# The order of P's transposes and the score matmuls in attention

## The chip, the cores and the metric

The kernel runs on one core of one Trainium2 chip. The metric is device time in microseconds for one execution of the whole program; lower is better.

## What is computed

One block of a model with gated cross-attention, for 8 sequences of 112 tokens (hidden size 512), each with 375 context rows:

```python
def _L0_xattn_ref(x, h_ctx_kv, ...):
    q, k, v = x @ wq, x @ wk, x @ wv               # 16 query heads, 4 kv heads, head size 128
    k_ctx, v_ctx = h_ctx_kv @ wk_ctx, h_ctx_kv @ wv_ctx
    # RMS norm of q, k, k_ctx; rotary embedding of q and k
    k_full = concatenate([k_ctx, k]); v_full = concatenate([v_ctx, v])   # 487 keys
    scores = einsum('blhd,bmhd->bhlm', q, k_full) * scale + mask
    probs = softmax(scores)
    out = einsum('bhlm,bmhd->blhd', probs, v_full)
    return out.reshape(B, L, NUM_HEADS * HEAD_DIM) @ wo

x = x + tanh(g_xattn[0]) * _L0_xattn_ref(_layernorm(x), ctx_2048, ...)
x = x + tanh(g_ffn[0]) * _L0_ffn_ref(_layernorm(x), ...)   # 8 experts, top 2, and a shared one
```

The change touches only the loop over heads in attention: scores, softmax, and P times V.

## The kernel before

Three stages run after one another: `self_projections` (Q, K and V of all tokens, to memory), `attention`, and the output projection with the feed-forward part. Each engine has its program written out by hand, and the engines meet only at semaphores. So the order on an engine is the order in which the code issues, and nothing reorders it.

Every fp32 product is made of three fp32r matmuls (`mm3`, lines 181 to 183): each operand is split into a high part, which ScalarE copies out, and a low part, which VectorE makes by subtraction.

**Attention** runs over 8 batches, in each over 4 groups (one kv head each), in each over 4 heads h. For one step (b, g, h) TensorE does:

- **S(h)**: the scores of head h of this group, one `mm3` of 112 x 488 into `sbank[h % 2]`. It waits for `exped`, the exponential of the head two before, which frees the bank. At h = 0 the step first waits for `qtlo`, the low part of this group's transposed Q.
- **P(h)**: `p_t`, four transposes (line 961) of the probabilities of head h of the group before, into `pbank[h % 2]`. It waits for `normed` (GpSimd has divided the row by its sum) and for `ptlo` of the head two before, which frees the bank.
- **pv(h)**: `pv_part`, a quarter of P times V of the group two before, one `mm3` of 128 x 448. At h = 0 it waits for `ptlo`: all four heads of that group must be split.
- **q**: at h = 1, `q_t`, four transposes of the next group's Q (line 916).

A table `pieces` puts work for the next batch behind certain steps: twelve matmuls of a projection of K ("k") or V ("v"), or four transposes of K ("t", line 951). Counting steps 0 to 15, TensorE has a "k" piece behind steps 2, 4 and 6, "v" behind 9, 11 and 13, and "t" behind 5, 7, 8 and 12. In the last batch there are no pieces. Steps 0, 1 and 2 have a "c" piece, which is GpSimd's alone.

The other engines, in the step of head h:

- ScalarE: at h = 3 the read of the finished `o_t` (`o_read`, which waits for pv(3) of this very group's steps), then `p_hi` of P(h) (line 783), at h = 2 `q_hi` (line 777), then the exponential of S(h) (line 806).
- VectorE: mask and row maximum of S(h) (line 877), at h = 0 and 2 the reciprocals of two row sums (line 870), the bias (line 886), `p_lo` of P(h) (line 860), at h = 2 `q_lo` (line 856), then the piece.
- GpSimd: at h = 0 and 2 `norm`, the division of two heads' rows (line 740), then the piece.

The order of P, S and pv in a step of TensorE before the change is: S(0), P(0), pv(0) at h = 0, and S(h), pv(h), P(h) at the others.

Of the kernel before, what the change touches and what calls it, by code (L numbers as in the profile page):

```python
# [99 lines left out]
def is_first(b, n=1):  # L100
    return isinstance(b, int) and b < n


def is_last(b):
    return isinstance(b, int) and b == B - 1
# [73 lines left out]
def mm3(nc, out, wh, wl, xh, xl, start, stop):  # L179

    nc.tensor.matmul(out, wh, xh, start=start, stop=False)  # L181
    nc.tensor.matmul(out, wh, xl, start=False, stop=False)  # L182
    return nc.tensor.matmul(out, wl, xh, start=False, stop=stop)  # L183
# [7 lines left out]
def keep_busy(nc, c, bank, n):  # L191


    for _ in range(n):
        nc.tensor.matmul(bank[:], c["identr"][:], c["identr"][:].unsqueeze(1).broadcast_to([128, 4, 128]), start=True, stop=True)
# [352 lines left out]
def attention(nc, io, scratch, banks, c, wch, wcl, tiles, wo, used, stored):  # L548
# [5 lines left out]
    with ExitStack() as ctx:  # L554
# [55 lines left out]
        def users_of(b):  # L610
            return users0 if is_first(b) else users

        def bank_of(b, piece):
            return mbank[users_of(b).index(piece) % 2]

        def schedule(eng, start, first_q, step, piece, tail):
            start()
            for p in users0[:7]:
                piece(0, 0, *p)
            first_q()  # L620
            for p in users0[7:]:
                piece(0, 0, *p)

            def batch(b, par, k):
                for g in range(NKV):
                    for h in range(REP):
                        step(b, par, k, g, h)
                        if not is_last(b):
                            for p in pieces.get(g * REP + h, []):
                                piece(b + 1, 1 - par, *p)  # L630

            over_batches(eng, batch)
            tail()

        def back(b, g, n):

            return b + (g - n) // NKV, (g - n) % NKV

        def exists(b, g):
            return not isinstance(b, int) or b >= 0  # L640

        with nc.Block() as block:
# [265 lines left out]
            @block.tensor  # L908
            def _(pe):
                def q_t(b, par, k, g):  # L910
                    pe.wait_ge(q_in[par], k * 16 + 16)
                    if not (is_first(b) and g == 0):
                        pe.wait_ge(qtlo, b * NKV + g)
                    for r in range(REP):
                        hh = g * REP + r
                        mm = nc.tensor.transpose(qbank[:, r * L:(r + 1) * L], q[par][:, hh * HD:(hh + 1) * HD], c["ident"][0:L, 0:L])
                    mm.then_inc(qtr, 1)

                def bank_read(b, kind, t):

                    if kind == "k":
                        pe.wait_ge(kscaled, b * NCT + t + 1)
                    elif kind == "v":
                        pe.wait_ge(vlo, b * NCT + t + 1)
                    else:
                        pe.wait_ge(ktlo, b * NKT + T_ORDER.index(t) + 1)

                def piece(b, par, kind, t):
                    if kind == "c":
                        return  # L930
                    use = users_of(b).index((kind, t))
                    bank = bank_of(b, (kind, t))
                    if use >= 2:
                        bank_read(b, *users_of(b)[use - 2])
                    elif not is_first(b):
                        bank_read(b - 1, *users[use - 2])
                    if kind in "kv":
                        pe.wait_ge(ctlo, b * NCT + t + 1)
                        i = 0 if kind == "k" else 1
                        for kt in range(KT):  # L940
                            mm = mm3(nc, bank[0:CR, :], ct[t][0][:, kt, :], ct[t][1][:, kt, :],
                                     wch[:, kt, i, :], wcl[:, kt, i, :], kt == 0, kt == KT - 1)
                        mm.then_inc(kproj if kind == "k" else vproj, 1)
                    else:
                        n = L if t == NCT else CR
                        if t == NCT:
                            pe.wait_ge(kself_in, b * 16 + 16)
                        else:
                            pe.wait_ge(kscaled, b * NCT + t + 1)
                        for h in range(NKV):  # L950
                            mm = nc.tensor.transpose(bank[:, h * CR:h * CR + n], ktok[0:n, t, h, :], c["ident"][0:n, 0:n])
                        mm.then_inc(ktr, 1)

                def p_t(b, g, h):
                    n = b * NH + g * REP + h
                    p = Pm[(g % 2) * REP + h]
                    pe.wait_ge(normed, n + 1)
                    if not (is_first(b) and g == 0 and h < 2):
                        pe.wait_ge(ptlo, n - 1)
                    for t in range(NKT):  # L960
                        mm = nc.tensor.transpose(pbank[h % 2][0:CR, t * L:(t + 1) * L], p[:, t * CR:(t + 1) * CR], c["ident"][0:L, 0:L])  # L961
                    mm.then_inc(ptr, 1)

                def pv_part(b, par, g, t):
                    n = b * NKV + g
                    if t == 0:
                        pe.wait_ge(ptlo, (n + 1) * REP)
                        if not (is_first(b) and g == 0):
                            pe.wait_ge(oev, n)
                    mm = mm3(nc, obank[:, 0:GW], V[par][0][:, t, g * HD:(g + 1) * HD], V[par][1][:, t, g * HD:(g + 1) * HD],  # L970
                             pT[g % 2][0][:, t, :], pT[g % 2][1][:, t, :], t == 0, t == NKT - 1)
                    if t == NKT - 1:
                        mm.then_inc(pv, 1)

                def step(b, par, k, g, h):
                    n = b * NH + g * REP + h
                    if h == 0:
                        pe.wait_ge(qtlo, b * NKV + g + 1)
                        if g == 0:
                            pe.wait_ge(ktlo, b * NKT + NKT)  # L980
                            pe.wait_ge(vlo, b * NCT + NCT)
                            pe.wait_ge(vslo, b + 1)
                    if not (is_first(b) and g == 0 and h < 2):
                        pe.wait_ge(exped, n - 1)
                    cols = slice(h * L, (h + 1) * L)
                    bank = sbank[h % 2]
                    mm3(nc, bank[0:L, 0:NSC], qT[g % 2][0][:, cols], qT[g % 2][1][:, cols],
                        kT[par][0][:, g, :], kT[par][1][:, g, :], True, True).then_inc(scored, 1)
                    if h == 0 and exists(*back(b, g, 1)):
                        p_t(*back(b, g, 1), h)  # L990
                    if exists(*back(b, g, 2)):
                        vb, vg = back(b, g, 2)
                        pv_part(vb, par if g >= 2 else 1 - par, vg, h)
                    if h and exists(*back(b, g, 1)):
                        p_t(*back(b, g, 1), h)
                    if h == 1 and g < NKV - 1:
                        q_t(b, par, k, g + 1)
                    elif h == 1 and not is_last(b):
                        q_t(b + 1, 1 - par, k + par, 0)

                def first_q():
                    pe.wait_ge(pads, 2 * REP + 8)
                    q_t(0, 0, 0, 0)

                def tail():
                    for h in range(REP):
                        pv_part(B - 1, 1, NKV - 2, h)
                        p_t(B - 1, NKV - 1, h)
                    for t in range(NKT):
                        pv_part(B - 1, 1, NKV - 1, t)  # L1010
                    keep_busy(nc, c, mbank[0], 10)

                schedule(pe, lambda: None, first_q, step, piece, tail)


# [876 lines left out]
```

## Time and profile before

| | us |
|---|---|
| median of 3 runs | 923.38 (922.6 to 923.73) |
| the profiled execution | 925.17 |
| its span, first to last instruction | 923.4 |
| TensorE matmuls busy in the span | 860.7 (93%) |
| VectorE / ScalarE / GpSimd busy | 613.5 / 472.5 / 370.8 |
| attention, from the first score matmul to the last pv | about 172 to 548.6 |
| one batch in the middle of attention | 48.6 |

In the timeline a row has its start from the beginning of the span, its length, the engine, the line, what is written from what, and how many instructions are merged in it; in brackets, how long the engine stood idle ahead of it and who released it. The end of a matmul is modelled, and matmuls overlap, so from one matmul to the next it is the starts that are to be compared. In names, `bank` is a PSUM bank, `k_t,q_t` are the operands of scores, `p_t,v_tok` of P times V, `ident,probs` of the transposes of P.

### The profile page before, as it was taken

The numbers are of one execution on the slowest core, as the hardware profiler recorded it, in microseconds if no ns is written. First come the engines' busy times: TensorE is split into PE (matmuls) and PEld (weight loads), VectorE is DVE, ScalarE is ACT, GpSimd is POOL, SyncE is SP. The second block draws the span as 40 slices with busy tenths as digits, with TensorE's granted clock in tenths as the row PEclk, the third lists the DMA queues.
The fourth block names the chain that finished last, engine by engine and source line by source line (L and its number), as shares of the span: only waits on it lengthen the run. The fifth ranks groups of instructions, "written<-read, shape, count | busy, mean of one in ns | idle before, by whom it ended". The sixth has DMA issues, their size and how long they took to land. (4 is left out here: it accounts for less than half of the span.)

```text
span 923.4 us, 13047 instructions
## 1 busy us (share of the span) xinstructions
PE 860.7 (93%) x4405; PEld 729.0 (79%) x4405; DVE 613.5 (66%) x1216; ACT 472.5 (51%) x841; POOL 370.8 (40%) x436
## 2 busy tenths in 40 slices
PE   4899999799999999999999988899999599999978
PEld 3778886588888888888888876688899498999855
DVE  6988744576777677767766845433463498999844
ACT  2642232466666666565666754211232387888720
POOL 2658852435344343535363310000026464554142
PEclk9999999999999999999999999999899899999989
DMA  7144457021313131221300137542403444231343
GB/s 264 58 153 167 138 182 191 22 72 44 90 41 94 41 88 47 58 77 55 80 15 17 31 102 241 162 133 103 143 12 98 120 123 159 70 91 58 131 127 135
DMA packets 72545, 93.19 MB, mean 101 GB/s; under 512 B 33392, under 2 KB 48416, under 8 KB 70304
## 3 DMA queue, kind: packets, MB, share of 16 engines
q1 hardware_dynamic: 62048, 72.34, 24.9%
q0 software_dynamic: 9424, 18.18, 6.8%
q10 hardware_dynamic: 1008, 1.84, 0.5%
q8 instruction: 36, 0.59, 0.3%
q14 instruction: 29, 0.24, 0.1%
HBM read 102.58 MB, written 27.62 MB: 141 GB/s over the span
## 5 line engine op out<-in xcount | busy, mean ns | idle before, releaser
L740 POOL TENSOR_SCALAR probs<-probs,row_inv 112x487 f32<-112x487 f32 x128 | 86.8, 691 | 171.7 <-DVE row_inv L870 171.7
L806 ACT ACTIVATE probs<-bank,neg_bias,rq 112x487 f32<-112x487 f32 x128 | 97.1, 759 | 41.8 <-DVE neg_bias L886 39.8
L783 ACT ACTIVATE p_t_hi<-bank 125x448 fp32r<-125x448 f32 x128 | 69.7, 545 | 50.7 <-PE bank L961 50.7
L860 DVE TENSOR_TENSOR p_t_lo<-bank,p_t_hi 125x448 fp32r<-125x448 f32 x128 | 79.4, 621 | 17.7 <-ACT p_t_hi L783 15.1
L877 DVE CUSTOM_DVE_ANT_0 bank<-bank,mask 112x487 f32<-112x487 f32 x128 | 85.0, 664 | 4.3 <-PE bank L183 4.3
L181 PE MATMUL bank<-wctx_hi,ctx_t_hi 128*125 128x512 f32 x192 | 79.8, 416 | 1.0 <-DVE k_tok L828 0.7
L961 PEld LDWEIGHTS bank<-ident,probs 112*125 112x125 f32 x512 | 75.7, 188 | 5.9
L182 PE MATMUL bank<-wctx_lo,ctx_t_hi 128*125 128x512 f32 x192 | 76.2, 397 | 0.0
L183 PE MATMUL bank<-wctx_hi,ctx_t_lo 128*125 128x512 f32 x192 | 76.0, 396 | 0.0
L961 PE MATMUL bank<-ident,probs 112*125 112x112 f32 x512 | 75.2, 269 | 0.0
L181 PE MATMUL bank<-w_hi,xt_hi 128*128 128x512 f32 x168 | 68.2, 406 | 5.6 <-DVE w_lo L425 5.1
L1645 DVE TENSOR_TENSOR expert_up_lo<-expert_raw,expert_up_hi 128x1408 fp32r<-128x1408 f32 x42 | 67.9, 1616 | 3.6 <-ACT expert_up_hi L1465 3.6
L182 PE MATMUL bank<-w_lo,xt_hi 128*128 128x512 f32 x168 | 67.4, 401 | 0.0
L183 PE MATMUL bank<-w_hi,xt_lo 128*128 128x512 f32 x168 | 67.3, 400 | 0.0
L1465 ACT ACTIVATE expert_up_hi<-expert_raw 128x1408 fp32r<-128x1408 f32 x42 | 57.9, 1379 | 3.8 <-DMA expert_raw<-in_wup,weight_index 3.7
L181 PE MATMUL bank<-k_t_hi,q_t_hi 128*112 128x488 f32 x128 | 54.4, 425 | 4.4 <-DVE q_t_lo L856 1.9
L181 PE MATMUL bank<-expert_up_hi,xg_t_hi 128*128 128x352 f32 x168 | 56.5, 336 | 1.7 <-DVE xg_t_lo L1654 1.4
L332 POOL TENSOR_TENSOR q_out<-rope_a,rope_b 128x512 f32<-128x512 f32 x35 | 45.0, 1296 | 30.3 <-DVE rope_b L499 18.5
L181 PE MATMUL bank<-p_t_hi,v_tok_hi 125*128 125x448 f32 x128 | 50.7, 396 | 5.4 <-DVE p_t_lo L860 4.1
L182 PE MATMUL bank<-expert_up_lo,xg_t_hi 128*128 128x352 f32 x168 | 54.1, 322 | 0.0
L183 PE MATMUL bank<-expert_up_hi,xg_t_lo 128*128 128x352 f32 x168 | 54.1, 322 | 0.0
L407 ACT ACTIVATE sq<-bank 128x512 f32<-128x512 f32 x35 | 20.8, 598 | 63.8 <-PE bank L183 45.6
(222 smaller groups left out, 2308.2 us busy)
## 6 DMA issues: line engine op xcount, KB each, us to landing
wraw<-in_wqkv SPq DMA_DIRECT2D x8, 1024.0 KB, 5.8
q_roped<-q_out SPq DMA_DIRECT2D x28, 256.0 KB, 2.0
q_tok<-q_roped SPq DMA_DIRECT2D x8, 896.0 KB, 5.6
attn_t<-o_t SPq DMA_DIRECT2D x32, 224.0 KB, 2.4
ctx_raw<-in_ctxt SPq DMA_DIRECT2D x8, 750.0 KB, 4.8
expert_rows<-wo_raw SPq DMA_DIRECT2D x21, 256.0 KB, 2.0
expert_raw<-attn_t SPq DMA_DIRECT2D x3, 1024.0 KB, 6.2
up_raw<-in_sw SPq DMA_DIRECT2D x5, 512.0 KB, 5.3
```

The costliest lines, as they stand in the source:

```text
L181: nc.tensor.matmul(out, wh, xh, start=start, stop=False)
L182: nc.tensor.matmul(out, wh, xl, start=False, stop=False)
L183: return nc.tensor.matmul(out, wl, xh, start=False, stop=stop)
L332: nc.gpsimd.tensor_tensor(qo[buf][:], ra[buf][:], rb[buf][:], ALU.add).then_inc(roped, 1)
L740: nc.gpsimd.tensor_scalar(p[:, 0:NKEY], p[:, 0:NKEY], ri[:, col:col + 1], 1.0, ALU.mult, ALU.mult).then_inc(normed, 1)
L783: nc.scalar.activation(pT[g % 2][0][:, :, h * L:(h + 1) * L], pbank[h % 2][0:CR, 0:NKT * L].rearrange("r (t l) -> r t l", t=NKT), ACT.Copy ...
L806: nc.scalar.activation(Pm[(g % 2) * REP + h][:, 0:NKEY], sbank[h % 2][0:L, 0:NKEY], ACT.Exp, bias=nb[:, col:col + 1], scale=c["rq"][:, bas ...
L860: nc.vector.tensor_tensor(pT[g % 2][1][:, :, h * L:(h + 1) * L], pbank[h % 2][0:CR, 0:NKT * L].rearrange("r (t l) -> r t l", t=NKT), f32(p ...
L877: nc.vector.tensor_tensor_reduce(out=scores, in0=scores, in1=mask[:], scale=1.0, scalar=MASKED, op0=ALU.add, op1=ALU.max, accum_out=mx[:, ...
L961: mm = nc.tensor.transpose(pbank[h % 2][0:CR, t * L:(t + 1) * L], p[:, t * CR:(t + 1) * CR], c["ident"][0:L, 0:L])
L1465: nc.scalar.activation(wuh[i % 2][:, up_cols(p)], raw[i % 2][:, up_cols(p)], ACT.Copy).then_inc(eup_hi, 1)
L1645: V.tensor_tensor(wul[i % 2][:, cols], raw[i % 2][:, cols], f32(wuh[i % 2][:, cols]), ALU.subtract).then_inc(eup_lo, 1)
```

## The change

In even steps P(h) is now issued first, ahead of S(h); in odd steps it stays last, behind pv(h). As before, the wait for `qtlo` stands at the head of step h = 0.

```diff
+                    if h % 2 == 0 and exists(*back(b, g, 1)):
+                        p_t(*back(b, g, 1), h)
                     if not (is_first(b) and g == 0 and h < 2):
                         pe.wait_ge(exped, n - 1)
                     cols = slice(h * L, (h + 1) * L)
                     bank = sbank[h % 2]
                     mm3(nc, bank[0:L, 0:NSC], ...).then_inc(scored, 1)
-                    if h == 0 and exists(*back(b, g, 1)):
-                        p_t(*back(b, g, 1), h)
                     if exists(*back(b, g, 2)):
                         vb, vg = back(b, g, 2)
                         pv_part(vb, par if g >= 2 else 1 - par, vg, h)
-                    if h and exists(*back(b, g, 1)):
+                    if h % 2 and exists(*back(b, g, 1)):
                         p_t(*back(b, g, 1), h)
```

The orders of VectorE, ScalarE, GpSimd and SyncE are the same in both kernels. TensorE's order at a change of group in the last batch, before (`p_los`, `q_los`, `normed`, `exped`, `o_read` are the semaphores; `probs7` is head 3 of one group, `probs0` head 0 of the next to be transposed):

```order
L961 MATMUL bank3<-ident,probs7 125x112 [waits p_los,normed]
L961 MATMUL bank3<-ident,probs7 125x112 x3
L181 MATMUL bank0<-k_t_hi1,q_t_hi1 112x488 [waits exped,q_los]
L182 MATMUL bank0<-k_t_lo1,q_t_hi1 112x488
L183 MATMUL bank0<-k_t_hi1,q_t_lo1 112x488
L961 MATMUL bank2<-ident,probs0 125x112 [waits p_los,normed]
L961 MATMUL bank2<-ident,probs0 125x112 x3
L181 MATMUL bank7<-p_t_hi1,v_tok_hi1 128x448 [waits o_read,p_los]
```

The same place after:

```order
L961 MATMUL bank3<-ident,probs7 125x112 [waits p_los,normed]
L961 MATMUL bank3<-ident,probs7 125x112 x3
L961 MATMUL bank2<-ident,probs0 125x112 [waits p_los,normed,q_los]
L961 MATMUL bank2<-ident,probs0 125x112 x3
L181 MATMUL bank0<-k_t_hi1,q_t_hi1 112x488 [waits exped]
L182 MATMUL bank0<-k_t_lo1,q_t_hi1 112x488
L183 MATMUL bank0<-k_t_hi1,q_t_lo1 112x488
L181 MATMUL bank7<-p_t_hi1,v_tok_hi1 128x448 [waits o_read,p_los]
```

P(0) and S(0) have changed places, and the wait for `q_los` is now P(0)'s.

TensorE's order in the middle of a group of the last batch, from P(1) of step 1 to S(3) of step 3, before (`probs5`, `6`, `7` are heads 1, 2, 3; `bank7` takes pv):

```order
L961 MATMUL bank3<-ident,probs5 125x112 x4
L916 MATMUL bank4<-ident,q_tok1 128x112 x4
L181 MATMUL bank0<-k_t_hi1,q_t_hi0 112x488
L182 MATMUL bank0<-k_t_lo1,q_t_hi0 112x488
L183 MATMUL bank0<-k_t_hi1,q_t_lo0 112x488
L181 MATMUL bank7<-p_t_hi0,v_tok_hi1 128x448
L182 MATMUL bank7<-p_t_lo0,v_tok_hi1 128x448
L183 MATMUL bank7<-p_t_hi0,v_tok_lo1 128x448
L961 MATMUL bank2<-ident,probs6 125x112 x4
L181 MATMUL bank1<-k_t_hi1,q_t_hi0 112x488
```

And after:

```order
L961 MATMUL bank3<-ident,probs5 125x112 x4
L916 MATMUL bank4<-ident,q_tok1 128x112 x4
L961 MATMUL bank2<-ident,probs6 125x112 x4
L181 MATMUL bank0<-k_t_hi1,q_t_hi0 112x488
L182 MATMUL bank0<-k_t_lo1,q_t_hi0 112x488
L183 MATMUL bank0<-k_t_hi1,q_t_lo0 112x488
L181 MATMUL bank7<-p_t_hi0,v_tok_hi1 128x448
L182 MATMUL bank7<-p_t_lo0,v_tok_hi1 128x448
L183 MATMUL bank7<-p_t_hi0,v_tok_lo1 128x448
L181 MATMUL bank1<-k_t_hi1,q_t_hi0 112x488
```

P(2) has moved ahead of S(2) and pv(2), to stand behind q. Where a "v" piece follows step 1, as behind steps 9 and 13, its twelve matmuls still lie between P(1) and P(2); behind step 11 they lie between P(3) and P(0). A "t" piece (behind steps 5 and 7) is itself transposes.

## Rows read from the trace of the kernel before

**Rows 1.** Table by stretches: duration, then each engine's busy us (instructions), clock, DMA.

```profile
183.00:506.00 323.00, 318.83 (x1755) 272.40 (x1754) 227.60 (x591) 200.63 (x436) 141.17 (x197) 1.00 0.21 59
```

**Rows 2.** TensorE's waits, 190 to 540: waiting line, releaser, us in total, times, longest.

```profile
PE bank L181 <- DVE q_t_lo L856: 1.9, 10, 0.2
PE bank L181 <- DVE p_t_lo L860: 1.5, 7, 0.2
```

**Rows 3.** Timeline, TensorE, last batch: start, us, engine, line, operation [idle before].

```profile
507.61 0.45 PE L181 MATMUL bank<-k_t_hi,q_t_hi 128*112 128x488 f32 x1 [0.19 <-DVE q_t_lo L856]
...
513.11 0.59 PE L961 MATMUL bank<-ident,probs 112*125 112x112 f32 x4
513.47 0.46 PE L181 MATMUL bank<-k_t_hi,q_t_hi 128*112 128x488 f32 x1
...
514.20 0.37 PE L181 MATMUL bank<-p_t_hi,v_tok_hi 125*128 125x448 f32 x1
...
514.83 0.59 PE L961 MATMUL bank<-ident,probs 112*125 112x112 f32 x4
515.60 0.45 PE L181 MATMUL bank<-k_t_hi,q_t_hi 128*112 128x488 f32 x1 [0.19 <-DVE q_t_lo L856]
...
516.33 0.59 PE L961 MATMUL bank<-ident,probs 112*125 112x112 f32 x4
517.03 0.47 PE L181 MATMUL bank<-p_t_hi,v_tok_hi 125*128 125x448 f32 x1
...
517.75 0.38 PE L181 MATMUL bank<-k_t_hi,q_t_hi 128*112 128x488 f32 x1
...
518.41 0.37 PE L181 MATMUL bank<-p_t_hi,v_tok_hi 125*128 125x448 f32 x1
```

**Rows 4.** Timeline, TensorE, a change of group where pv alone waits.

```profile
468.43 0.38 PE L181 MATMUL bank<-p_t_hi,v_tok_hi 125*128 125x448 f32 x1
...
470.94 0.47 PE L181 MATMUL bank<-p_t_hi,v_tok_hi 125*128 125x448 f32 x1 [0.22 <-DVE p_t_lo L860]
```

**Rows 5.** Timeline, ScalarE, same stretch of the last batch.

```profile
513.74 0.55 ACT L783 ACTIVATE p_t_hi<-bank 125x448 fp32r<-125x448 f32 x1 [0.81 <-PE bank L961]
...
515.33 0.55 ACT L790 ACTIVATE o_t<-bank 128x448 f32<-128x448 f32 x1
515.76 0.56 ACT L783 ACTIVATE p_t_hi<-bank 125x448 fp32r<-125x448 f32 x1
```

**Rows 6.** Timeline, VectorE, same stretch.

```profile
514.32 0.62 DVE L860 TENSOR_TENSOR p_t_lo<-bank,p_t_hi 125x448 fp32r<-125x448 f32 x1 [0.58 <-ACT p_t_hi L783]
514.86 0.61 DVE L856 TENSOR_TENSOR q_t_lo<-bank,q_t_hi 128x448 fp32r<-128x448 f32 x1
515.39 0.66 DVE L877 CUSTOM_DVE_ANT_0 bank<-bank,mask 112x487 f32<-112x487 f32 x1
...
516.15 0.21 DVE L886 TENSOR_SCALAR neg_bias<-row_max,rq 112x1 f32<-112x1 f32 x1
516.35 0.62 DVE L860 TENSOR_TENSOR p_t_lo<-bank,p_t_hi 125x448 fp32r<-125x448 f32 x1
...
518.61 0.67 DVE L877 CUSTOM_DVE_ANT_0 bank<-bank,mask 112x487 f32<-112x487 f32 x1 [0.21 <-PE bank L183]
```

**Rows 7.** Timeline, TensorE, a P with k's transposes behind it.

```profile
434.17 0.59 PE L961 MATMUL bank<-ident,probs 112*125 112x112 f32 x4
434.60 0.59 PE L951 MATMUL bank<-ident,k_tok 125*128 125x125 f32 x4
```

**Rows 8.** Timeline, VectorE, ahead of a change of batch.

```profile
504.67 0.69 DVE L845 TENSOR_TENSOR v_tok_lo<-bank,v_tok_hi 125x512 fp32r<-125x512 f32 x1 [1.78 <-ACT v_tok_hi L762]
505.28 0.66 DVE L877 CUSTOM_DVE_ANT_0 bank<-bank,mask 112x487 f32<-112x487 f32 x1
...
506.86 0.61 DVE L856 TENSOR_TENSOR q_t_lo<-bank,q_t_hi 128x448 fp32r<-128x448 f32 x1
```

**Rows 9.** Timeline, GpSimd, last batch.

```profile
513.71 1.36 POOL L740 TENSOR_SCALAR probs<-probs,row_inv 112x487 f32<-112x487 f32 x2 [2.51 <-DVE row_inv L870]
```

## Prediction

> **What bounds the kernel now.** I read the table by stretches first, then the list of TensorE's waits, and last the timeline of one group of four heads, engine by engine. Letters used below: S(h) is the three score matmuls of head h of the present group, P(h) the four transposes of head h of the group before, pv(h) the three matmuls of a quarter of P times V of the group before that, q the four transposes of the next group's Q, k a transposition of K for the next batch.
>
> In attention TensorE is busy 318.83 of 323.00 us, at a granted clock of 1.00 [rows 1], so a new order of its instructions can give back only what little it waits. The list of its waits from 190 to 540 us has two lines: ten times S for q_t_lo, seven times pv for p_t_lo, 3.4 us together [rows 2]. That understates them, because the modelled end of a matmul reaches into the wait (and a pv behind an S that waited isn't listed); starts show more. In the last batch, where no pieces for a next batch stand between the steps, P(3) starts at 514.83 and S(0) at 515.60, 0.77 us; P(2) before a free S takes 0.36 (513.11 to 513.47), so S(0) waits 0.41. P(0) starts at 516.33 and pv(0) at 517.03, 0.70, so pv(0) waits 0.34 [rows 3]. One group lasts 7.99 us (507.61 to 515.60) [rows 3]. The ten places with this pair of waits are the seven changes of batch and three changes of group in the last batch. The seven with pv(0) alone lie at one change of group in each of seven batches; from 468.43 to 470.94 [rows 4], where the order ahead of it (pv, P, S, P) takes 0.62 + 0.36 + 0.73 + 0.36 = 2.07, it waits 0.44. At the other changes a piece covers the latency. That makes 10 x 0.75 + 7 x 0.44 = 10.6 us, the most that any order could give back.
>
> Why it waits there: two chains end together at pv(0). On ScalarE, P(2) at 513.11 is followed by the copy of p_t_hi at 513.74, then q_t_hi and an exponential, the read of o_t at 515.33, and p_t_hi of head 3 at 515.76 [rows 5]. On VectorE p_t_lo(2) 514.32, q_t_lo 514.86, the maximum of head 3 515.39, its bias 516.15, p_t_lo(3) 516.35, and pv(0) 0.68 later [rows 3, 6]. S(0) hangs on q_t_lo, 0.74 after its start.
>
> **The change, part by part.**
>
> *What moves.* Only TensorE's order: P(0) goes in front of S(0), P(2) in front of S(2) and pv(2). Nothing is added or removed; VectorE, ScalarE, GpSimd and the DMA queues keep their order. The wait for q_t_lo stays at the head of the step, so it now holds P(0), with S(0) behind it.
>
> *Joined transposes.* P(1), q, P(2) now touch at two of four places of a batch, and P(3), P(0) at three of four (once with k between); elsewhere twelve projection matmuls stand between. That is 5 x 7, less one in the first group of all (no P yet), and 7 in the last batch: 41 joins. What is a join worth? Behind P, S takes 0.73 (513.47 to 514.20) against 0.66 where no transposes went before (517.75 to 518.41), so leaving a transposing block costs 0.07 [rows 3]. But a P followed by another transposing block lasts 0.43 (434.17 to 434.60) [rows 7] where one followed by S lasts 0.36. 0.36 + 0.07 and 0.43 are the same: the join gives 0.00. The other reading is that the 0.07 is a switch which joined blocks share, and P's 0.43 is that of k's larger weights; then the 24 joins that lie under no wait give 24 x 0.07 = 1.7 us. I take 0, since 0.43 is measured on just such a pair. The Trainium skill (TensorE: Matmul & The Clock Gate, LDWEIGHTS) gives a weight load as its columns over 1.2 GHz; an estimate from it is 4 x 125 / 1.2 = 417 ns for a P wherever it stands, which also leaves nothing for a join, and the trace agrees with 0.43 [rows 7].
>
> *P(2) earlier.* ScalarE gets p_t_hi(2) and q_t_hi done before the exponential of head 2 is due, so its long chain from P(2) falls away. What is late next is VectorE, whose order is fixed: maximum of head 2, bias, p_t_lo(2), q_t_lo, maximum of head 3, bias, p_t_lo(3). It now begins with S(2), which stands behind P(2). From pv(0) to pv(0) of the next group without pieces:
> pv(0) 0.72, S(1) 0.66, pv(1) 0.63 [rows 3], P(1) 0.43 [rows 7], q 0.39 (between the 0.36 of a block before a matmul and the 0.43 of one before transposes), P(2) 0.36: S(2) at 3.19. To its maximum 0.86 (517.75 to 518.61) plus 0.07 behind transposes: 4.12. Maximum to bias 0.76, bias to p_t_lo 0.20, p_t_lo to q_t_lo 0.54, q_t_lo to maximum 0.53, again 0.76 and 0.20: 7.11. p_t_lo(3) to pv(0) 0.68: 7.79 [rows 3, 6]. Against 7.99 that is 0.20 us gained per group. TensorE itself fits: q_t_lo at 5.62 lets P(0) start 0.74 later, at 6.36, S(0) at 6.72, and pv(0) could be had at 7.45, so 0.34 of wait is left in front of pv(0). Three such changes give 0.6 us. The last group has no q and ends on the chain below: 0.
>
> *Change of batch, seven times.* Here a v_tok_lo subtraction stands in front of the maximum of head 2 on VectorE (504.67, then 505.28), and q_t_lo follows at 506.86 [rows 8]. The projection ahead of it doesn't move, so 505.28 stays, and 0.76 + 0.20 + 0.54 from there is 506.78: q_t_lo comes 0.08 earlier, pv(0) too. 7 x 0.08 = 0.6 us.
>
> *The change of group with pv(0) alone waiting, seven times.* pv(3) starts at 468.43 and pv(0) at 470.94, 2.51 us [rows 4]. In between lie the end of pv(3), the read of o_t, p_t_hi(3), p_t_lo(3), in that order on ScalarE and VectorE before and after. TensorE's own work there (pv(3), P(3), P(0), S(0): 0.62 + 0.43 + 0.36 + 0.73 = 2.14) is shorter. Gain 0.
>
> *The moved P's own inputs.* P waits for the normalised row from GpSimd. Where it is tightest (no pieces), the first of the pair runs from 513.71 for 0.68 [rows 9], and its P(0) starts at 516.33, 1.9 later. P(0) moves ahead by S's 0.73 and the 0.20 of the shorter group, and the normalisation back by up to 0.36, as P(2) stands ahead of the S(2) that it hangs on: 0.6 remain. P(2) moves ahead by 0.73 + 0.63 = 1.36 us, and its row is normalised two steps sooner than P(0)'s against its use, so it has more. Cost 0; if that cover failed, lateness would first eat the 0.34 left in front of pv(0).
>
> *Sum.* 0.6 + 0.6 = 1.2 us. The profiled execution took 925.17 us (span 923.4), so it would take 924.0. It stands 1.79 above the median of 923.38; from the median the forecast is 922.2 us. Bounds: q at 0.32 or 0.43 and S to maximum at 0.86 or 1.00 move a group by 0.1 either way, the change of batch gives from 0 to 0.32; together 0.2 to 2.2 us, 921.2 to 923.2.
>
> **The rivals.**
>
> *It reaches the floor (faster).* If VectorE's chain is shorter than I sum it, pv(0) still can't come sooner than 2.51 after pv(3) [rows 4], against 2.83 now (514.20 to 517.03) [rows 3]: 0.32 at ten places, 3.2 us, 920.2. For it: my chain is only 0.12 longer than this floor in the last batch (a gain of 0.20 against 0.32). Against: at seven of the ten places the v_tok_lo row pins VectorE. If also the joins are worth 1.7 us, 918.5.
>
> *All waits go.* 10.6 us, 912.8. The 2.51 speaks against it; only a chance for what I overlook.
>
> *Joins cost (slower).* A block between two blocks lasts 0.43, and what follows the last still pays 0.07, perhaps more as the queue of weight loads grows. P(1), q, P(2) lie on the chain to pv(0). If each of the 24 joins under no wait cost 0.12, that is 2.9 us, less the gain of 1.2: 925.1; with the gain gone too, since a later P(2) makes the maximum of head 2 later, 926.3. It decides from 1.2 / 24 = 0.05 a join. The only evidence is one pair [rows 7], which says 0.00.
>
> *The clock.* Granted clock is 1.00 through attention, with P, q and k together already there: twelve transposes. Now sixteen may stand together. Should the clock fall to 1.2 GHz in one such place for 3 us in each of seven batches, it costs 1.5 us each, 10 us, 933. The Trainium skill (TensorE: Matmul & The Clock Gate, Part 4: PE-mode transpose) says that transposes don't count as busy for the clock; the rows at 1.00 show that blocks of this length pass.
>
> *It does little of what it says.* Three of eight pairs per batch are kept apart by projection matmuls; that is in the sum.
>
> **How the numbers follow.** Forecast 922.2 with 0.70; floor or joins worth something 0.15; all waits or something else fast 0.02; joins or the moved P's inputs cost 0.11; clock 0.02. About 0.2% (1.85 us) is what a measurement of this kernel can tell from no change, so the forecast counts as the same. The floor, at 3.2 us, is faster: 0.17. Slower over 0.2%: 0.12. Same: 0.71. The range reaches from the floor to past the small end of the gain with the spread of the runs (922.6 to 923.73) on it: 920.0 to 924.1.
>
> **What would show it.** In the profile after: q_t_lo no longer holds S(0) for 0.4 but P(0) for about 0.3 at a change of batch and for next to nothing in the last batch; pv(0) still waits some 0.3 to 0.4, for p_t_lo; a group of the last batch takes 7.8; P, q, P, S start 0.43, 0.39, 0.36 apart; the places with pv(0) alone waiting still show 2.51 from pv(3) to pv(0); VectorE has q_t_lo right behind p_t_lo(2), and ScalarE waits before the exponential of head 2. I am wrong if a group without pieces is at or over 7.99, if starts in joined blocks are over 0.45 apart, or if anything outside attention moves.

## The result and the profile after

| | before | with the change |
|---|---|---|
| median | 924.38 us (20 runs, 921.55 to 927.28) | 921.22 us (20 runs, 918.77 to 924.43) |
| ratio | 1 | 0.9969, 95% interval 0.9957 to 0.998 |
| span of the profiled execution | 923.4 us | 919.9 us |
| attention: first score matmul to end of the last pv | 376.55 us (172.06 to 548.61) | 374.04 us (173.60 to 547.64) |
| a group of the last batch, pv(0) to pv(0) | 7.99, 8.00, 7.99 | 7.69, 7.67, 7.67 |

The change makes the kernel 0.31% faster, about 2.9 us, and 2.5 us of that can be found in attention. The length of attention is the ruler for all that follows. It ends where the first matmul of the next stage starts. From 183 to 506 us the granted clock is 1.00 in every profile. Each kernel has one profile; the three kernels in which P(2) stands earlier and q and P(3) where they were agree in this length to 0.10 us, and the two in which P(2) isn't moved to 0.07, so differences of 0.1 us are not told apart here. Whole spans scatter more: one of these kernels has attention as long as before (376.62) and a span of 919.7 against 923.4.

The row of the table by stretches that answers to [rows 1], and the list of TensorE's waits from 190 to 540 us that answers to [rows 2]:

```profile
183.00:506.00 323.00, 320.41 (x1760) 270.60 (x1759) 226.59 (x593) 201.28 (x442) 142.19 (x199) 1.00 0.21 59
```

```profile
PE bank L181 <- DVE p_t_lo L860: 2.7, 8, 1.3
```

TensorE is 1.6 us busier in 323 us (attention starts 1.5 us later in this profile, so the two windows don't cover quite the same steps). The ten waits of S for q_t_lo are gone. Of the eight that are left, one of 1.3 us is at the very end, where the loop runs out; it was there before too, at 540.31, just outside the list.

TensorE in a group without pieces, the same place as [rows 3]; first a pv(0), then P(1), q, P(2), S(2), and behind them pv(3), P(3) and P(0) in one row, S(0), pv(0):

```profile
509.02 0.47 PE L181 MATMUL bank<-p_t_hi,v_tok_hi 125*128 125x448 f32 x1
...
511.01 0.59 PE L961 MATMUL bank<-ident,probs 112*125 112x112 f32 x4
511.44 0.55 PE L916 MATMUL bank<-ident,q_tok 112*128 112x112 f32 x4
511.82 0.60 PE L961 MATMUL bank<-ident,probs 112*125 112x112 f32 x4
512.19 0.45 PE L181 MATMUL bank<-k_t_hi,q_t_hi 128*112 128x488 f32 x1
...
514.20 0.37 PE L181 MATMUL bank<-p_t_hi,v_tok_hi 125*128 125x448 f32 x1
...
514.82 1.08 PE L961 MATMUL bank<-ident,probs 112*125 112x112 f32 x8
515.68 0.45 PE L181 MATMUL bank<-k_t_hi,q_t_hi 128*112 128x488 f32 x1
...
516.71 0.47 PE L181 MATMUL bank<-p_t_hi,v_tok_hi 125*128 125x448 f32 x1
```

VectorE in the same stretch, answering to [rows 6], and ScalarE, answering to [rows 5]:

```profile
513.12 0.67 DVE L877 CUSTOM_DVE_ANT_0 bank<-bank,mask 112x487 f32<-112x487 f32 x1 [0.28 <-PE bank L183]
...
513.89 0.21 DVE L886 TENSOR_SCALAR neg_bias<-row_max,rq 112x1 f32<-112x1 f32 x1
514.02 0.61 DVE L860 TENSOR_TENSOR p_t_lo<-bank,p_t_hi 125x448 fp32r<-125x448 f32 x1
514.55 0.61 DVE L856 TENSOR_TENSOR q_t_lo<-bank,q_t_hi 128x448 fp32r<-128x448 f32 x1
515.08 0.66 DVE L877 CUSTOM_DVE_ANT_0 bank<-bank,mask 112x487 f32<-112x487 f32 x1
...
515.84 0.21 DVE L886 TENSOR_SCALAR neg_bias<-row_max,rq 112x1 f32<-112x1 f32 x1
516.03 0.62 DVE L860 TENSOR_TENSOR p_t_lo<-bank,p_t_hi 125x448 fp32r<-125x448 f32 x1
```

```profile
512.81 0.54 ACT L783 ACTIVATE p_t_hi<-bank 125x448 fp32r<-125x448 f32 x1
513.23 0.55 ACT L777 ACTIVATE q_t_hi<-bank 128x448 fp32r<-128x448 f32 x1
514.14 0.76 ACT L806 ACTIVATE probs<-bank,neg_bias,rq 112x487 f32<-112x487 f32 x1 [0.35 <-DVE neg_bias L886]
...
515.02 0.55 ACT L790 ACTIVATE o_t<-bank 128x448 f32<-128x448 f32 x1
515.46 0.54 ACT L783 ACTIVATE p_t_hi<-bank 125x448 fp32r<-125x448 f32 x1
```

Before, ScalarE started the same exponential at once behind its copies:

```profile
514.60 0.76 ACT L806 ACTIVATE probs<-bank,neg_bias,rq 112x487 f32<-112x487 f32 x1
```

On ScalarE p_t_hi(2) and q_t_hi are now over before the exponential of head 2, which now waits for its bias (0.35) and starts at once behind it. So the read of o_t, 515.02, waits for nothing but pv(3): 0.82 after 514.20, p_t_hi(3) 0.44 later, p_t_lo(3) 0.57 later, pv(0) 0.68 later, 2.51 in all. Before, the late P(2) made those copies late, and they pushed the exponential and all behind it: pv(3) also started at 514.20, but the read of o_t came at 515.33 [rows 5], 1.13 later, and the same distance was 2.83. The 0.31 between 1.13 and 0.82 is the gain of a group. VectorE was freed with it: its p_t_lo(2) had stood idle 0.58 for p_t_hi(2) [rows 6], and now follows its bias at once.

A change of batch, VectorE, answering to [rows 8], and pv(3), P(3) with P(0), S(0) and pv(0) of TensorE there:

```profile
504.91 0.69 DVE L845 TENSOR_TENSOR v_tok_lo<-bank,v_tok_hi 125x512 fp32r<-125x512 f32 x1 [1.79 <-ACT v_tok_hi L762]
505.52 0.66 DVE L877 CUSTOM_DVE_ANT_0 bank<-bank,mask 112x487 f32<-112x487 f32 x1
...
506.27 0.21 DVE L886 TENSOR_SCALAR neg_bias<-row_max,rq 112x1 f32<-112x1 f32 x1
506.41 0.61 DVE L860 TENSOR_TENSOR p_t_lo<-bank,p_t_hi 125x448 fp32r<-125x448 f32 x1
506.94 0.61 DVE L856 TENSOR_TENSOR q_t_lo<-bank,q_t_hi 128x448 fp32r<-128x448 f32 x1
...
508.23 0.21 DVE L886 TENSOR_SCALAR neg_bias<-row_max,rq 112x1 f32<-112x1 f32 x1
508.36 0.61 DVE L860 TENSOR_TENSOR p_t_lo<-bank,p_t_hi 125x448 fp32r<-125x448 f32 x1
```

```profile
506.44 0.37 PE L181 MATMUL bank<-p_t_hi,v_tok_hi 125*128 125x448 f32 x1
...
507.06 1.23 PE L961 MATMUL bank<-ident,probs 112*125 112x112 f32 x8
508.06 0.46 PE L181 MATMUL bank<-k_t_hi,q_t_hi 128*112 128x488 f32 x1
...
509.02 0.47 PE L181 MATMUL bank<-p_t_hi,v_tok_hi 125*128 125x448 f32 x1
```

P(3) and P(0) take 1.00 there against 0.43 + 0.36 free, so P(0) waits about 0.2 for q_t_lo; in the last batch they take 0.86, so it waits 0.07. pv(0) starts 0.96 and 1.03 behind S(0), where S takes 0.73: it still waits 0.23 and 0.30.

From pv(0) to pv(0), the four groups of a batch in the middle of attention take, with the change of batch first:

| | change of batch | behind the first group | second | third |
|---|---|---|---|---|
| before | 11.18 | 10.47 | 13.70 | 13.22 |
| with the change | 10.87 | 10.47 | 13.75 | 13.30 |

### The profile page after: what moved, and what is told of

Its sections match the earlier page's. It is cut to its first block and busy times, and to the rows that moved or that the text cites. A ratio compares the mean times of both kernels' runs of the same rounds, so it can differ in the third digit from the quotient of the medians.

```text
span 919.9 us, 13024 instructions
## 1 busy us (share of the span) xinstructions
PE 861.2 (94%) x4405; PEld 726.0 (79%) x4405; DVE 611.9 (67%) x1216; ACT 471.3 (51%) x841; POOL 370.5 (40%) x436
## 5 line engine op out<-in xcount | busy, mean ns | idle before, releaser
L961 PEld LDWEIGHTS bank<-ident,probs 112*125 112x125 f32 x512 | 72.0, 188 | 5.3
```

## Experiments

Each is told by the length of attention in its profile and by the ratio of its runs to those of the kernel before.

| kernel | attention, us | group without pieces | ratio (95%) |
|---|---|---|---|
| before | 376.55 | 7.99 | 1 |
| the change | 374.04 | 7.68 | 0.9969 (0.9957 to 0.998) |
| only P(2) moved | 373.98 | 7.68 | 0.9964 (0.994 to 0.9988) |
| only P(0) moved | 376.62 | 8.00 | 0.9998 (0.9985 to 1.0011) |
| P(2) between S(2) and pv(2) | 373.94 | 7.68 | 0.9965 (0.9952 to 0.9978) |
| change, early q, early P(3) | 370.13 | 7.23 | 0.9921 (0.9902 to 0.994) |
| change, early P(3) | 372.35 | 7.61 | 0.9934 (0.9902 to 0.9966) |
| change, early q | 375.84 | 7.69 | 0.9987 (0.997 to 1.0004) |
| change, both early where it waits | 368.32 | 7.24 | 0.9893 (0.987 to 0.9915) |
| early q and P(3), P(2) apart | 370.28 | 7.22 | 0.9913 (0.988 to 0.9946) |

### Which of the two moves, or the joins?

The theory: the gain is ScalarE's chain from P(2). The rivals: transposes that touch save their restart, or P(0) ahead of S(0) does it. Three kernels tell them apart, all edits of the kernel before.

Only P(2) moved:

```diff
+                    if h == 2 and exists(*back(b, g, 1)):
+                        p_t(*back(b, g, 1), h)
                     if not (is_first(b) and g == 0 and h < 2):
                         pe.wait_ge(exped, n - 1)
...
-                    if h and exists(*back(b, g, 1)):
+                    if h % 2 and exists(*back(b, g, 1)):
                         p_t(*back(b, g, 1), h)
```

> Only P(2) is moved ahead of S(2) and pv(2); P(0) stays behind S(0). The ruler is the length of attention in the profile, from the first score matmul to the end of the last pv: 376.5 us before, 374.0 with the change. Theory (ScalarE's chain from P(2) is what fell away): all of the gain is here, 374.0 to 374.3, a group without pieces 7.67, pv(3) to pv(0) 2.51; whole time 0.2 to 0.4% under before. Rival 1 (joined transposes save their restart): this kernel has 17 of the 41 joins, so about 40% of the gain, 375.5. Rival 2 (P(0) ahead of S(0) gives it): 376.5.

Only P(0) moved:

```diff
+                    if h == 0 and exists(*back(b, g, 1)):
+                        p_t(*back(b, g, 1), h)
                     if not (is_first(b) and g == 0 and h < 2):
                         pe.wait_ge(exped, n - 1)
...
-                    if h == 0 and exists(*back(b, g, 1)):
-                        p_t(*back(b, g, 1), h)
```

> Only P(0) is moved ahead of S(0); P(2) stays behind pv(2). Theory: ScalarE's chain P(2), p_t_hi, q_t_hi, exponential, o_t, p_t_hi(3) is untouched, so attention stays at 376.5 us and a group without pieces at 7.99; whole time within 0.2% of before. Rival 1 (joins): 24 of 41 joins, about 60% of the gain, 375.0. Rival 2 (P(0) gives it): 374.0.

P(2) ahead of pv(2) only, touching no transposes:

```diff
-                    if h == 0 and exists(*back(b, g, 1)):
+                    if h % 2 == 0 and exists(*back(b, g, 1)):
                         p_t(*back(b, g, 1), h)
                     if exists(*back(b, g, 2)):
                         ...
-                    if h and exists(*back(b, g, 1)):
+                    if h % 2 and exists(*back(b, g, 1)):
                         p_t(*back(b, g, 1), h)
```

> P(2) between S(2) and pv(2), P(0) behind S(0): P(2) is 0.6 us earlier than before, but touches no other transposes. Theory: P(2) starts 1.48 after P(1); p_t_hi(2) and q_t_hi are done before the exponential of head 2 is due, p_t_lo(3) is then bound by the read of o_t alone, so 2.51 from pv(3) to pv(0), a group 7.7, attention 374.0 to 374.3 as with the change. Rival 1 (joins): no join, so 376.5.

Measured 373.98, 376.62 and 373.94. P(2) alone is the whole of the gain, P(0) none of it, and the third kernel has no new join and all of the gain. Both rivals fall. (The first and the third lie 0.02 and 0.06 under the 374.0 to 374.3 expected, less than this ruler tells apart.)

With only P(0) moved, the wait for q_t_lo has gone over to its weight loads, ten times, and pv(0) starts no sooner. The list of waits, weight loads of TensorE, and then pv(3), P(3) and P(0) together, S(0), pv(0):

```profile
PEld bank L961 <- DVE q_t_lo L856: 2.9, 10, 0.3
```

```profile
513.59 0.37 PE L181 MATMUL bank<-p_t_hi,v_tok_hi 125*128 125x448 f32 x1
...
514.21 1.39 PE L961 MATMUL bank<-ident,probs 112*125 112x112 f32 x8
515.37 0.45 PE L181 MATMUL bank<-k_t_hi,q_t_hi 128*112 128x488 f32 x1
...
516.42 0.47 PE L181 MATMUL bank<-p_t_hi,v_tok_hi 125*128 125x448 f32 x1 [0.16 <-DVE p_t_lo L860]
```

pv(3) to pv(0) is 2.83, as before. In the third kernel P(1), S(2), P(2), pv(2), then pv(3) and pv(0):

```profile
509.14 0.59 PE L961 MATMUL bank<-ident,probs 112*125 112x112 f32 x4
...
509.88 0.45 PE L181 MATMUL bank<-k_t_hi,q_t_hi 128*112 128x488 f32 x1
...
510.62 0.59 PE L961 MATMUL bank<-ident,probs 112*125 112x112 f32 x4
510.98 0.45 PE L181 MATMUL bank<-p_t_hi,v_tok_hi 125*128 125x448 f32 x1
...
512.33 0.38 PE L181 MATMUL bank<-p_t_hi,v_tok_hi 125*128 125x448 f32 x1
...
514.84 0.47 PE L181 MATMUL bank<-p_t_hi,v_tok_hi 125*128 125x448 f32 x1 [0.21 <-DVE p_t_lo L860]
```

P(2) starts 1.48 after P(1), where it was 2.09 before (511.02 to 513.11). That is enough: pv(3) to pv(0) is 2.51.

These kernels show that it is P(2). They don't part the two engines that wait for it, for a late P(2) delays ScalarE's exponential and VectorE's p_t_lo(2) alike. The rows before say how close the two are: p_t_lo(3) could have started at 516.28 by its bias (516.15, and 0.13 for that step where nothing else is waited for), and at 516.33 by its copy (515.76, and 0.57). ScalarE's chain ended last, by 0.05. So by these rows a cure for ScalarE alone would have given some 0.05 of the 0.31 (an estimate, not tried): P(2) earlier gives it all because it frees both.

### What stands behind the 2.51

Two more edits, alone and together, on top of the change. Early P(3): it goes ahead of pv(3), and ScalarE copies it ahead of its read of o_t.

```diff
 # ScalarE's step
+                    if exists(*back(b, g, 1)):
+                        p_hi(*back(b, g, 1), h)
                     if h == REP - 1 and exists(*back(b, g, 2)):
                         o_read(*back(b, g, 2))
-                    if exists(*back(b, g, 1)):
-                        p_hi(*back(b, g, 1), h)
 # TensorE's step, behind the scores
+                    if h == 3 and exists(*back(b, g, 1)):
+                        p_t(*back(b, g, 1), h)
...
-                    if h % 2 and exists(*back(b, g, 1)):
+                    if h == 1 and exists(*back(b, g, 1)):
                         p_t(*back(b, g, 1), h)
```

> On top of the change only P(3) ahead of pv(3) and p_t_hi(3) ahead of the read of o_t on ScalarE; q stays in step 1. It asks which chain stands right behind the 2.51 us from pv(3) to pv(0). Theory: VectorE's, from the maximum of head 2 through q_t_lo to p_t_lo(3), with 0.13 us from a bias to p_t_lo where the copy is there in time: 3.17 + 0.94 + 0.76 + 0.13 + 0.53 + 0.53 + 0.76 + 0.13 + 0.68 = 7.63 a group without pieces (7.67 with the change), nothing at the changes of batch, 0.13 at the seven places with pv alone waiting; less 0.05 to 0.1 where P(3) no longer touches other transposes. Attention 373.0 to 374.0 against 374.04. Rival: only the read of o_t holds pv(0), VectorE has room: groups 7.3, attention 370 to 371.

Early q: the next group's Q is transposed at the end of step 0 and not of step 1, and `q_hi` and `q_lo` stand in step 1, ahead of `p_hi` and `p_lo`, and not in step 2 behind them.

```diff
 # ScalarE; VectorE likewise with q_lo and p_lo
+                    if h == 1 and not (is_last(b) and g == NKV - 1):
+                        q_hi(*back(b, g, -1))
                     if exists(*back(b, g, 1)):
                         p_hi(*back(b, g, 1), h)
-                    if h == 2 and not (is_last(b) and g == NKV - 1):
-                        q_hi(*back(b, g, -1))
 # TensorE
-                    if h == 1 and g < NKV - 1:
+                    if h == 0 and g < NKV - 1:
                         q_t(b, par, k, g + 1)
-                    elif h == 1 and not is_last(b):
+                    elif h == 0 and not is_last(b):
                         q_t(b + 1, 1 - par, k + par, 0)
```

> On top of the change only the next Q's transposes, copy and subtraction one step earlier; P(3) stays behind pv(3). Theory: the 2.51 from pv(3) to pv(0) stays, so groups without pieces stay at 7.67; at a change of batch 2.58 becomes 2.51, 0.5 us in all; q_t_lo in step 1 makes k_tok late once in a batch, 0.3 us seven times. Attention 374 to 376 against 374.04. Rival: q_t_lo was what held pv(0): groups 7.3, attention 371.

Both together:

> On top of the change: P(3) ahead of pv(3), p_t_hi(3) ahead of the read of o_t on ScalarE, and the transposes of the next Q one step earlier (behind pv(0)) with their copy and subtraction in step 1. Theory: 2.51 from pv(3) to pv(0) is pv(3) and P(3) on TensorE, the read of o_t and p_t_hi(3); with P(3) first it goes, and with q_t_lo out of step 2 VectorE's chain is 0.53 shorter. Groups without pieces 7.2, the changes of batch lose 0.4, the seven places with pv alone waiting lose 0.2: attention 368 to 370 us, whole time 0.9% under before. Rival: a new wait takes their place (S(1) for the exponential of head 3, or P(2) for the normalised rows), then attention is 373 or more.

Early P(3) alone: 372.35, groups 7.61. The theory's 7.63 holds and its rival's 7.3 doesn't: once the read of o_t is out of the way, VectorE's chain stands 0.07 behind it. VectorE there, the bias and p_t_lo of head 2, whose maximum started at 510.55, then the bias and p_t_lo of head 3, behind which pv(0) starts at 514.06:

```profile
511.32 0.21 DVE L886 TENSOR_SCALAR neg_bias<-row_max,rq 112x1 f32<-112x1 f32 x1
511.45 0.61 DVE L860 TENSOR_TENSOR p_t_lo<-bank,p_t_hi 125x448 fp32r<-125x448 f32 x1
...
513.26 0.21 DVE L886 TENSOR_SCALAR neg_bias<-row_max,rq 112x1 f32<-112x1 f32 x1
513.39 0.61 DVE L860 TENSOR_TENSOR p_t_lo<-bank,p_t_hi 125x448 fp32r<-125x448 f32 x1
```

Both steps from a bias to p_t_lo are 0.13 (511.32 to 511.45, 513.26 to 513.39). Attention as a whole came out 0.65 shorter than the 373.0 to 374.0 expected. The places where pv(0) waits alone went from 10.47 to 10.30, 0.04 each more than I had reckoned; the last group went from 7.30 to 6.74, which I had left out; and the cost for P(3) standing apart from other transposes didn't show.

Early q alone: 375.84, 1.8 longer than the change. Groups without pieces stay at 7.69, for the 2.51 stands; at a change of batch 0.06 goes (10.87 to 10.81, so 2.51 is reached there too); and the second stretch of a batch is 14.13 against 13.75, 0.38 where 0.3 was expected. Early q and early P(3) together: 370.13, 3.9 shorter than the change, groups 7.23 as expected, 0.13 over the range of 368 to 370 for attention. So these are two chains, one right behind the other, and either edit alone meets the other chain.

The second stretch is 14.14 there too. VectorE of the kernel with both edits, q_t_lo and k_tok with p_t_lo(1) left out between them; the line of the list of waits, weight loads of TensorE; and TensorE, a pv and the projection behind it:

```profile
476.01 0.62 DVE L856 TENSOR_TENSOR q_t_lo<-bank,q_t_hi 128x448 fp32r<-128x448 f32 x1
...
477.07 0.68 DVE L828 TENSOR_TENSOR k_tok<-bank,crk 125x512 f32<-125x512 f32 x1
```

```profile
PEld bank L181 <- DVE k_tok L828: 2.9, 6, 0.5
```

```profile
476.92 0.37 PE L181 MATMUL bank<-p_t_hi,v_tok_hi 125*128 125x448 f32 x1
...
477.81 0.49 PE L181 MATMUL bank<-wctx_hi,ctx_t_hi 128*125 128x512 f32 x1
```

q_t_lo, now in step 1, pushes k_tok to 477.07, and the projection, which needs the bank that k_tok reads, starts 0.89 after pv(2), where a pv takes 0.62; the first three matmuls of the projection then take 0.80 (477.81 to 478.61) and not 0.70. The list has this line in the kernels with an early q in every group, and not with the change. So there is a new wait, as the rival had said, though at neither of the places it named.

### A version that beats both

`early(b, g)` is true for the last batch and for the first and last group of the others, where pv(0) waits at the end; only there q and P(3) are early.

```diff
+        def early(b, g):
+            return is_last(b) or g in (0, NKV - 1)
 # TensorE
-                    if h == 1 and g < NKV - 1:
+                    if h == (0 if early(b, g) else 1) and g < NKV - 1:
                         q_t(b, par, k, g + 1)
+                    if h == 3 and early(b, g) and exists(*back(b, g, 1)):
+                        p_t(*back(b, g, 1), h)
...
 # the same condition for q_hi, q_lo and the order of p_hi and o_read
```

> As the kernel with early q and early P(3) (370.13 us of attention), but only in the groups ahead of a waiting pv(0): the first and last group of a batch, and the last batch. In the two others q, P(3), the read of o_t and q_t_lo stand as with the change, so that k_tok isn't late and the transposes stay joined. Theory: the group of 14.14 goes back to 13.75 and all else stays: 7 x 0.39 less, attention 367.5 to 368.2, whole time about 0.9% under before. Rival: the gains at the other groups depend on those orders: 369.5 or more.

Attention 368.32, 0.1 over the range expected; stretches 10.42, 10.34, 13.75, 13.30. The second went back from 14.14 to 13.75, as reckoned. But the third didn't stay: it was 13.18 with q and P(3) early everywhere, and is 13.30 (once 13.50) now, as with the change, which costs 1.0 us in all. So 1.8 us came of the 7 x 0.39 = 2.7 reckoned. Whole time 914.51 us against 924.17 before in the same session, ratio 0.9893. It is 1.07% faster than before, 0.85% to 1.3%; the 8.2 us of attention are 0.9%.

### The price of a join, by itself

In the kernel with early q and early P(3) nothing waits in a group without pieces, and P(1) and P(2) touch. Here they are taken apart:

```diff
-                    if h % 2 == 0 and exists(*back(b, g, 1)):
+                    if h == 0 and exists(*back(b, g, 1)):
                         p_t(*back(b, g, 1), h)
...
-                    if h == 3 and exists(*back(b, g, 1)):
+                    if h >= 2 and exists(*back(b, g, 1)):
                         p_t(*back(b, g, 1), h)
```

> As the kernel with early q and early P(3), but P(2) between S(2) and pv(2), so that P(1) and P(2), joined there and under no wait, stand apart at 17 places. It prices a join by itself. Theory: 0.43 + 0.36 joined is what 0.36 and 0.36 with 0.07 in what follows comes to: a join is worth 0.00, attention 370.0 to 370.5, groups without pieces 7.2. Rival: each join saves 0.07, attention 371.3, groups 7.3.

Measured 370.28 against 370.13: 0.15 over 17 places, 0.01 us a join, and hardly more than this ruler tells from nothing. The rival's 371.3 is out. P(1), S(2), P(2), pv(2), S(3):

```profile
510.46 0.59 PE L961 MATMUL bank<-ident,probs 112*125 112x112 f32 x4
510.82 0.45 PE L181 MATMUL bank<-k_t_hi,q_t_hi 128*112 128x488 f32 x1
...
511.55 0.59 PE L961 MATMUL bank<-ident,probs 112*125 112x112 f32 x4
511.91 0.45 PE L181 MATMUL bank<-p_t_hi,v_tok_hi 125*128 125x448 f32 x1
...
512.60 0.38 PE L181 MATMUL bank<-k_t_hi,q_t_hi 128*112 128x488 f32 x1
```

0.36 + 0.73 + 0.36 + 0.69 = 2.14; joined, the two P took 0.79 in one row (509.85 to 510.64), then S(2) 0.73 and pv(2) 0.63 (to 511.37 and 512.00): 2.15.

## Why the prediction was right or wrong

The forecast, 922.2 us, lies beside the 921.22 measured, and the range of 920.0 to 924.1 holds it. That nearness is in part luck: 922.2 was reckoned down from a median of 923.38, and the runs made with the change's own gave 924.38 for the kernel before, from which the same sum makes 923.2. The gain is the fair test. The forecast was of one too small to tell from none (1.2 us, 0.13%), at 0.71, with 0.17 for a faster kernel, and it can be told: 0.31%, from 0.20% to 0.43%. In attention it is 2.51 us, twice what the sum said and over its bounds of 0.2 to 2.2; the range holds it because it was drawn as far as the floor.

- **Which chain goes.** Right, and shown: the P(2) experiments have all of the gain, and p_t_hi(2) and q_t_hi are done before the bias of head 2, for which the exponential then waits 0.35.
- **Which chain is next.** VectorE's, said the sum. That holds at a change of batch, where pv(0) comes 2.58 after pv(3). In the last batch it is the 2.51 by way of the read of o_t that holds pv(0), and VectorE's chain ends just under it.
- **Joins at 0.00.** Right: 0.01 measured alone. In the rows after, P(1), q, P(2), S(2) start 0.43, 0.38, 0.37 apart; the sum had 0.43, 0.39, 0.36. The estimate of 417 ns for a P from the Trainium skill (TensorE: Matmul & The Clock Gate, LDWEIGHTS) lies beside the 0.43 of P(1). It doesn't hold for a P wherever it stands, as the prediction had it: P(2) ahead of S takes 0.36 to 0.37, and q, for which the same estimate gives 4 x 128 / 1.2 = 427 ns, takes 0.38.
- **P(0) and its inputs at 0.** Right: 376.62 with P(0) alone. It moves small sums about, 0.06 less at a change of batch (11.12), 0.05 more in the second stretch (13.75), and the rows say why: with P(0) moved, pv(0) stands behind S(0) and no longer behind transposes, so the 0.07 that these leave to what follows falls ahead of pv(0)'s start. The second stretch then ends 0.05 later, and at a change of batch the maximum of head 2 comes 7.36 after the pv(0) that the stretch begins with, where it was 7.42. No work is gained or lost by it.
- **The group without pieces, 7.79.** Here the sum failed, by a term that was mis-sized: "bias to p_t_lo 0.20". I took it from [rows 6], 516.15 to 516.35, and used it twice. But that p_t_lo hadn't followed its bias, it had waited for p_t_hi(3), 0.59 before it at 515.76 [rows 5]: I had written myself that the two chains ended together there. With the copy done in time it is 0.13 (513.89 to 514.02 after). The chain with 0.13 twice gives 7.65; VectorE alone measures 7.61. Either lies under the 2.51 of the other chain, which sets 7.68. The gain is 0.31 a group, not 0.20.
- **The change of batch, 0.08.** The same term, and more: 11.18 fell to 10.87. Of these 0.31, 0.06 is the shift of pv(0) just told; with only P(2) moved it is 10.93, and 0.25 is the gain. q_t_lo comes 1.42 after the maximum of head 2 and not 1.58 (I had reckoned 1.50), and the next step from bias to p_t_lo is also 0.13 (508.23 to 508.36). I let pv(0) inherit only what q_t_lo gained, as if the rest of VectorE's way to it had no slack in it, while that rest held the wait for ScalarE too. This step is most of the miss: 7 x 0.31 = 2.1 where 0.6 stood.
- **The places with pv(0) alone, 0.** Right: 10.47 before and after.
- **The rivals.** What came is nearly the one I called the floor (3.2 us at ten places, 920.2): 2.51 from pv(3) is reached in the last batch, and 2.58 at a change of batch. The argument against it, that v_tok_lo pins VectorE at seven of ten places, was true as to the start of the chain, but for the 0.06 above, and wrong as to its length. Clock and joins as a cost didn't come.

Against this gain of 3.1 the second and third stretches give back 0.6: 7 x 0.31 + 3 x 0.31 less 0.6 is the 2.5 measured. That, and part of the 7 x 0.31, is the shift of pv(0): with only P(2) moved the two stretches keep their lengths, and 7 x 0.25 + 3 x 0.31 makes 2.7 against 2.57 measured.

## What to carry to other kernels

A start-to-start distance is the price of a step only if the later instruction waited for nothing else; where two chains end at the same place, each row near it holds a piece of the other. Take the distance from a place where its input was long there, or give it both values. And before an order is changed for what it puts side by side, ask which engine's queue the moved instruction feeds: P(2) was worth 0.31 us a group because of what was queued behind its copy on ScalarE, and because of the subtraction on VectorE that waited for that copy. When the first chain was gone here, the next stood 0.07 us behind it, and only both edits together gave the full gain.

## What the runs showed of the hardware

Blocks of four fp32 transposes of P cost TensorE the same joined or apart, within 0.01 us a join (0.15 us over 17): a block in front of another lasts 0.43 us, one in front of fp32r matmuls 0.36, and the first fp32r group behind it takes 0.07 more. With eight to sixteen transposes in a row, at several places of each batch, the granted clock stayed at 1.00 from 183 to 506 us. The Trainium skill (TensorE: Matmul & The Clock Gate, Part 4: PE-mode transpose) says that transposes don't count as busy for the clock; runs of this length, 1.6 us at most, don't lower it here.
